# A transformer tower on one core: the attention stage as one unrolled block with the output rows inside it

**Trace summary.** How to read it: one execution, slowest core, us unless ns; L and a number is a source line. 1 busy time by engine, 2 the same in 40 slices (tenths; PEclk the granted TensorE clock), 3 DMA queues, 4 the chain that set the end, 5 groups by cost and what they waited for, 6 DMA issues and landing times. The chain is left out here.

```text
span 4608.6 us, 57967 instructions
## 1 busy us (share of the span) xinstructions
PE 3623.8 (79%) x15458; PEld 2173.9 (47%) x15459; DVE 2330.3 (51%) x6780; ACT 1307.3 (28%) x2624; POOL 1253.4 (27%) x2191
## 2 busy tenths in 40 slices
PE   7788888887679789997697595698579659588767
PEld 5255555555534445554344263222434435356445
DVE  0599999997266311113363223475466311278232
ACT  1333333333225211111352111365225212211222
POOL 0388888887021100000211102100021110266000
PEclk9788888888789889998798697799789879799889
DMA  2333333331122010000220401211032030100000
GB/s 92 101 72 71 68 71 69 74 74 37 32 88 77 6 42 21 20 0 26 83 75 13 175 28 44 82 57 33 24 88 77 4 138 23 37 6 0 20 20 19
DMA packets 116692, 240.59 MB, mean 52 GB/s; under 512 B 18195, under 2 KB 83093, under 8 KB 111893
## 3 DMA queue, kind: packets, MB, share of 16 engines
q1 hardware_dynamic: 95556, 200.71, 16.3%
q10 hardware_dynamic: 17874, 29.40, 1.8%
q0 software_dynamic: 3072, 8.39, 0.5%
HBM read 194.41 MB, written 42.21 MB: 51 GB/s over the span
## 5 line engine op out<-in xcount | busy, mean ns | idle before, releaser
L1278 DVE TENSOR_REDUCE sm_MX<-sm_at 128x1 f32<-128x512 f32 (+3 forms) x784 | 487.8, 654 | 227.1 <-PE sm_at L1157 159.4
L597 PEld LDWEIGHTS cell_so<-cell_SQ,cell_ident 128*128 128x128 f32 x2048 | 427.9, 221 | 135.7 <-issue 110.6
L609 PE MATMUL cell_kb<-KN,cell_sel 128*128 128x512 f32 x512 | 344.3, 761 | 181.8 <-DVE cell_T L640 177.4
L597 PE MATMUL cell_so<-cell_SQ,cell_ident 128*128 128x128 f32 x2048 | 479.3, 396 | 5.5 <-POOL cell_SQ L709 5.5
L687 ACT ACTIVATE cell_S<-cell_T 128x128 f32<-128x128 f32 x1024 | 283.7, 277 | 643.1 <-DVE cell_T L647 638.4
L718 POOL TENSOR_TENSOR cell_BS<-cell_S,BT 128x128 f32<-128x128 f32 x1024 | 415.8, 406 | 176.6 <-ACT cell_S L687 116.3
L1260 ACT ACTIVATE sm_EX<-sm_bt 128x1024 f32<-128x1024 f32 (+2 forms) x416 | 371.3, 921 | 271.0 <-PE sm_bt L1176 198.5
L1606 PE MATMUL ex_first<-XT,ex_w 128*128 x896 | 407.5, 599 | 26.4 <-DMA ex_w<-in_e_w 14.3
L1153 PE MATMUL sm_at<-sm_KS,sm_QS 96*128 96x512 bf16 (+3 forms) x1024 | 304.2, 347 | 124.6 <-DMA sm_KS<-split_k 96.9
L219 POOL TENSOR_TENSOR Y<-H,Y 128x1024 f32<-128x1024 f32 x33 | 87.1, 2666 | 1141.9 <-POOLq L1572 828.8
L647 DVE TENSOR_TENSOR cell_T<-cell_BS,cell_T 128x128 f32<-128x128 f32 x1024 | 297.4, 290 | 24.2 <-POOL cell_BS L718 6.1
(11 more groups left out here) (351 smaller groups left out, 5424.1 us busy)
## 6 DMA issues: line engine op xcount, KB each, us to landing
cell_QB<-queries SPq DMA_DIRECT2D x64, 512.0 KB, 7.7
Y<-queries SPq DMA_DIRECT2D x64, 512.0 KB, 8.5
sp_w<-in_e_w ACTq DMA_DIRECT2D x28, 1024.0 KB, 12.8
split_q<-hd_parts SPq DMA_DIRECT2D x96, 128.0 KB
split_k<-hd_parts SPq DMA_DIRECT2D x96, 128.0 KB
sm_QS<-split_q SPq DMA_DIRECT2D x64, 192.0 KB
sm_KS<-split_k SPq DMA_DIRECT2D x64, 192.0 KB
ex_w<-in_e_w SPq DMA_DIRECT2D x12, 768.0 KB, 6.8
```

Of the source, the lines that this page charges most:

```text
L597: mm = pe.matmul(so3, ident[:], SQ[(i - 1) % 2][:, :, :, j], start=(j == 0), stop=(j == HD - 1))
L609: pe.matmul(kb[g % 4][:], sel[i % 2][:], KN[:, 2 * pp:2 * pp + 2, :], start=True, stop=True).then_inc(kb_ready, 1)
L1278: dve.tensor_reduce(MX[hg % 2][:, qt, heads[0]:heads[-1] + 1], at[(NA * hg + i) % 2][:, 0:len(heads) * n] .rearrange("p (h k) -> p h k", k=n),
```

**Old kernel.**

- time, median of 3 runs: 4608.37 us (4606.01 to 4611.33)
- profiled execution: 4610.56 us, span 4608.6 us
- TensorE matmul busy: 3623.8 us, 79%
- VectorE busy: 2330.3 us, 51%
- ScalarE busy: 1307.3 us, 28%
- GpSimd busy: 1253.4 us, 27%
- mean granted TensorE clock: 0.874 of full speed

**Reference program.**

```python
q = q * cos + _rotate_half(q) * sin          # first and fourth attention
k = k * cos + _rotate_half(k) * sin
scores = einsum('bqhd,bkhd->bhqk', q, k) / sqrt(16)
scores = where(causal, scores, -1e30)         # not in the third attention
y = einsum('bhqk,bkhd->bqhd', softmax(scores), v).reshape(B, T, 256) @ wo
```

**Patch.** The three blocks become one, fully unrolled over sequences and units. The pieces of the diff that matter:

- Projections are unrolled; TensorE reads X itself where it read a copy of it (XS) for v. F and R have two buffers each where they had four. The loads of the parts of the first two units stand between the stores of the later sequences (`k == 6`, `k == 8`).
- Both score passes have three PSUM banks of 512 columns; before, the first pass had two of 512 and the second two of 1024. The exponential is taken in steps of at most 512 columns, 11 in a causal unit (6 before) and 16 in the other (8 before).
- ScalarE copies the weighed values out, where VectorE did.
- The row sums of a unit go to DRAM and back by DMA, spread over 32 rows each on the way; VectorE inverts this 128x512 tile, and GpSimd multiplies it into the unit's result. The spreading matmul is gone.
- An output row tile (`out_rows`) is multiplied eight units behind, at the end of a unit; eight of the sixteen are left for after the last unit.

```diff
-        at = [s.ps(f"at{i}", [P, T]) for i in range(2)]
-        bt = [s.ps(f"bt{i}", [P, 2 * T]) for i in range(2)]
+        at = [s.ps(f"at{i}", [P, T]) for i in range(3)]
+        bt = [s.ps(f"bt{i}", [P, T]) for i in range(3)]
...
+                def share(k):
+
+                    if 0 <= k - 2 < U:
+                        u = k - 2
+                        sp.wait_ge(ao_ready, u + 1)
+                        if u >= 2:
+                            sp.wait_ge(share_spread[u % 2], 16 * (u // 2))
+                        sp.dma_start(share_d[u % 2], AO[AD:P:Q4, u % NG, u // NG * T:(u // NG + 1) * T]) \
+                            .then_inc(share_stored[u % 2], 16)
+                    if 0 <= k - 3 < U:
+                        u = k - 3
+                        sp.wait_ge(share_stored[u % 2], 16 * (u // 2 + 1))
+                        if u >= 2:
+                            sp.wait_ge(ao_scaled, u - 1)
+                        sp.dma_start(RB[u % 2][:], share_d[u % 2].unsqueeze(1).to_broadcast([AG, Q4, T])) \
+                            .then_inc(share_spread[u % 2], 16)
...
-                load(0, 0)
-                load(0, 1)
+                for k in range(4 * B):
+                    store(k)
+                    if k == 6:
+                        load(0, 0)
+                    if k == 8:
+                        load(0, 1)
                 units(sp, turn)
+                for k in range(U, U + 3):
+                    share(k)
...
+                def scale(u):
+                    if u < 0:
+                        return
+
+                    pool.wait_ge(inverted, u + 1)
+                    part = AO[:, u % NG, u // NG * T:(u // NG + 1) * T]
+                    pool.tensor_tensor(part, part, RB[u % 2][:], ALU.mult).then_inc(ao_scaled, 1)
...
-                    bank = at[(NA * hg + i) % 2]
-                    if not (isinstance(index, int) and index < 2):
-
-                        pe.wait_ge(a_max, index - 1)
+                    bank = at[index % 3]
+                    if index >= 3:
+
+                        pe.wait_ge(a_max, index - 2)
...
+                    out_rows(NG * b + hg - LAG)
+
+                def out_rows(n):
+                    if n < 0:
+                        return
+                    b = n // TB
+                    if n % TB == 0:
+                        pe.wait_ge(ao_scaled, NG * (b + 1))
+                    pe.wait_ge(mt_ready, min(n + LAG + 2, U))
+                    if n:
+                        pe.wait_ge(y_copied, n)
+                    for g in range(NG):
+                        mm = pe.matmul(yp, AO[:, g, n * P:(n + 1) * P], wo[:, g, :],
+                                       start=(g == 0), stop=(g == NG - 1))
+                    mm.then_inc(y_mm, 1)
...
+                def copy_out(u):
+                    act.wait_ge(pv_mm, TB * (u + 1))
+                    act.activation(AO[:, u % NG, u // NG * T:(u // NG + 1) * T], pv[:], ACT.Copy).then_inc(ao_ready, 1)
...
                 def turn(b, hg):
                     ahead = after(b, hg, 2)
                     if ahead:
 
-                        dve.wait_ge(max_split, NG * ahead[0] + ahead[1] + 1)
+                        dve.wait_ge(max_split, NG * ahead[0] + ahead[1] - 1)
                     for i in range(NA):
-                        if i == NA - TAIL // 2:
-                            copy_out(b, hg)
+                        if i == NA // 2:
+                            invert(NG * b + hg - 3)
                         if ahead:
                             maxima(*ahead, i)
 
+                def invert(u):
+                    if u < 0:
+                        return
+                    dve.wait_ge(share_spread[u % 2], 16 * (u // 2 + 1))
+                    dve.reciprocal(RB[u % 2][:], RB[u % 2][:]).then_inc(inverted, 1)
...
+                for n in range(U - LAG, U):
+                    out_rows(n)
```

More of the change, by code:

```diff
@@ L813, with stage_attention @@
 MAX_ROWS = slice(QK_ROWS, QK_ROWS + NP)
-def stage_heads(nc, X, V, split_d, w, bias_cols, v_bias, rope):
+def stage_attention(nc, X, Y, V, ident_d, split_d, share_d, w, bias_cols, v_bias, causal, rope=None, out_bias=None):
     turned = rope is not None
[L822 to L972, removed]
@@ L975, in stage_softmax @@
-def stage_softmax(nc, V, AO, split_d, ident_d, causal):
+    n_load = 2 + turned
+    tiles = [(n, half) for half in range(2) for n in range(2)]
+    LAG = 8
     if causal:
@@ L984, in stage_softmax @@
         a_steps += [(qt, range(h, h + 1)) for qt in (2, 3) for h in range(AG)]
-        b_steps = [(0, range(0, 2)), (0, range(2, 4)), (1, range(0, 2)), (1, range(2, 4)),
-                   (2, range(0, 4)), (3, range(0, 4))]
+        b_steps = [(kt, range(h, h + 1)) for kt in (0, 1) for h in range(AG)]
+        b_steps += [(2, range(0, 2)), (2, range(2, 4)), (3, range(0, 4))]
     else:
         a_steps = [(qt, range(h, h + 1)) for qt in range(TB) for h in range(AG)]
-        b_steps = [(kt, range(h, h + 2)) for kt in range(TB) for h in (0, 2)]
+        b_steps = [(kt, range(h, h + 1)) for kt in range(TB) for h in range(AG)]
     NA, NB = len(a_steps), len(b_steps)
@@ L998, in stage_softmax @@
     with ExitStack() as stack:
-        s = Space(nc, stack, "sm" + str(nc.next_id()))
+        s = Space(nc, stack, "at" + str(nc.next_id()))
+        AO = s.sb("AO", [P, NG, B * T])
+        if V is None:
+            V = s.sb("V", [P, NT, D])
+        wo = w["o"]
+        bc = s.sb("bc", [P, 4])
+        bv = s.sb("bv", [P, D])
+        cs = s.sb("cs", [P, 2, T]) if turned else None
+        RA = [s.sb(f"RA{i}", [P, T]) for i in range(2)] if turned else None
+        RS = [s.sb(f"RS{i}", [P, T]) for i in range(2)] if turned else None
+        F = [s.sb(f"F{i}", [P, T]) for i in range(2)]
+        R = [s.sb(f"R{i}", [P, T]) for i in range(2)]
+        parts = [s.sb(f"parts{i}", [P, NP, T], BF16) for i in range(4)]
         ident = s.sb("ident", [P, P])
@@ L1010, in stage_softmax @@
         MT = [s.sb(f"MT{i}", [AG * NP, T], BF16) for i in range(2)]
-        EX = s.sb("EX", [P, TB, AG, T])
-        at = [s.ps(f"at{i}", [P, T]) for i in range(2)]
-        bt = [s.ps(f"bt{i}", [P, 2 * T]) for i in range(2)]
+        EX = [s.sb(f"EX{kt}", [P, AG, T - q0[kt]]) for kt in range(TB)]
+        at = [s.ps(f"at{i}", [P, T]) for i in range(3)]
+        bt = [s.ps(f"bt{i}", [P, T]) for i in range(3)]
         pv = s.ps("pv", [P, T])
-        mt = s.ps("mt", [P, TB, P], BF16)
-        loaded = s.sem("loaded")
+        my = s.ps("my", [P, 2, D])
+        mt = my[:, 1, :].bitcast(BF16).rearrange("p (j t) -> p j t", t=P)
+        yp = my[:, 0, :]
+        pj = [(at[0], at[1]), (bt[0], bt[1])]
+        vb = [at[2][:].rearrange("p (j d) -> p j d", d=D), bt[2][:].rearrange("p (j d) -> p j d", d=D)]
+        RB = F
+        U = B * NG
+        loaded = s.sem("loaded")
+        inverted = s.sem("inverted")
+        share_stored = [s.sem(f"share_stored{i}") for i in range(2)]
+        share_spread = [s.sem(f"share_spread{i}") for i in range(2)]
+        ao_scaled = s.sem("ao_scaled")
+        y_mm = s.sem("y_mm")
+        y_copied = s.sem("y_copied")
+        bo_loaded = s.sem("bo_loaded")
+        w_loaded = s.sem("w_loaded")
+        p_mm = s.sem("p_mm")
+        p_free = s.sem("p_free")
+        rotated = s.sem("rotated")
+        f_ready = s.sem("f_ready")
+        high_ready = s.sem("high_ready")
+        rest_ready = s.sem("rest_ready")
+        mid_ready = s.sem("mid_ready")
+        low_ready = s.sem("low_ready")
+        stored = [s.sem(f"stored{i}") for i in range(4)]
+        v_mm = s.sem("v_mm")
+        v_copied = s.sem("v_copied")
         identb_ready = s.sem("identb_ready")
@@ L1040, in units @@
         def units(eng, turn):
-            with eng.Fori(0, B - 1) as b:
+            for b in range(B):
                 for hg in range(NG):
                     turn(b, hg)
-            for hg in range(NG):
-                turn(B - 1, hg)
         drawn_all, masks_drawn = [], []
@@ L1052, in load @@
                 def load(b, hg):
-                    sp.wait_ge(b_mm, NB * (NG * b + hg + 1))
+                    u = NG * b + hg
+                    if u >= 4:
+                        sp.wait_ge(b_mm, NB * (u - 3))
+                    if hg < 2:
+                        for i in range(4):
+                            sp.wait_ge(stored[i], 16 * NP * (b + 1))
                     row = 0
@@ L1058, in load @@
                         heads = slice(hg % 2 * AG, (hg % 2 + 1) * AG)
-                        q, k = (split_d[n][ds(b, 1), hg // 2, :, :, heads, :] for n in range(2))
+                        q, k = (split_d[n][b:b + 1, hg // 2, :, :, heads, :] for n in range(2))
                         sp.dma_start(QS[hg][rows, :, :],
@@ L1068, in maxima @@
                 def maxima(b, hg):
-                    sp.wait_ge(mt_ready, NG * b + hg + 2)
+                    sp.wait_ge(mt_ready, NG * b + hg + 1)
```

(198 more changed lines are left out.)

93 lines of the change are left out of this document (3 added, 90 removed).

**After the run.** Faster: a run takes 2.6% less time than it did.

The changed kernel takes 4490.24 us (median of 4 runs, 4484.16 to 4495.67) against 4609.85 us for the kernel before in the same comparison: a ratio of 0.9741, 95% interval 0.9725 to 0.9758. It is 120 us faster.

The account below looks back on a forecast made before the run. TensorE was taken to set the pace in the units. Per attention, 55 us saved around them less 13 us of inversion stall gives 42; four make 168, so 4608 - 168 = 4440 us, range 4380 to 4505.

Parts of the forecast that it names:

- TensorE sets the pace of the units: In the softmax units TensorE was taken as the bound: busy 76 of 80 us at full clock, VectorE 55.
- The gain outside the inversion: Around the units, where TensorE waits or runs half-empty, the change was to save 55 us an attention.
- early keys and the clock after them: Start of an attention: loads made during the projections remove the key wait and half-clock first passes, 28 us.
- barriers and copies: Barriers, the copy of X and loop turns were to give some 8 us an attention.
- the output block: End of an attention, 58 us: eight row tiles move into units (14 us), 25 us stay at the end, saving 19.
- An output row in a unit: Each of the sixteen output row tiles was taken to cost 1.8 us; eight of them move into the units.
- The stall by the inversion: In each unit, about 3.5 us of inversion amid the maxima, partly hidden by three banks: 0.8 us stall, 13 an attention.
- Both engines are nearly full: In the units, VectorE's maxima plus inversion come to 10.5 us, 14 in the third attention, nearly filling VectorE and TensorE.
- The way to the slower side: All inversions exposed, 224 us, plus 96 us waiting for spread sums, against 220 saved: 4708 us; slower had chance 0.05.

**Why the prediction was right in direction and range, and which step missed.**

The forecast was 4440 us within 4380 to 4505; the kernel went from 4610 to 4490 us. The gain forecast was 168 us, the gain measured 120.

**The main cause.** Joining the three blocks, loading the first keys early and giving both score passes three PSUM banks takes work and waits off TensorE; with the inversion cut to 16 of 512 columns the kernel took 4375 us, 235 us less than before. The full inversion on VectorE, once in each of the 64 units, gives 115 us of this back. Both together are the measured 120 us. Of the 235 us, two parts were measured by themselves: the early loads with 39 us (with the full inversion), and the new banks with their shorter exponential steps with 48 us (with the short one). The remaining 148 us go with the joined blocks and the smaller output block, by subtraction only.

**TensorE sets the pace of the units: right.** It was busy 76 of 80 us at full clock before. Without the long inversion it is busy 43.4 of 44 us in units with output rows. What stands in TensorE's way, or adds to it, sets the unit.

**The gain outside the inversion: right in sum, wrong in its parts, and so in part luck.** The forecast had 28 us an attention for early keys and the clock after them, 8 for barriers and copies, and 19 net for the output block: 55, or 220 for four; 235 were measured without the long inversion. But the early loads were sized at 112 us for four attentions, and putting them back behind the last store cost only 39 us. The wait of 17.7 us for keys did return, yet the start grew by only 7 us in the second attention, by 6 in the third and by 15 to 16 us in the turned ones: a part of TensorE's wait lies over other waits that have to be sat out as well, as the 6.7 us for the last values. The new banks had no term of their own in this sum: with the short inversion they and the shorter steps are worth 48 us (a causal unit of 9.5 us in place of 10.3). An output row in a unit, sized at 1.8 us, cost 2.0 to 2.1. The loads brought 73 us less than forecast and everything else 88 us more, and the two errors nearly cancel.

**The stall by the inversion: this step missed.** The forecast said that three banks hide part of the 3.5 us and that 0.8 us of stall a unit remains, 13 us an attention, some 52 us in all. It is 115 us, 1.8 us a unit. The length was right: 3.34 us. The banks were also rightly named as a help: with the old banks and steps the same inversion costs 179 us. Two things were underrated. While TensorE waits for a free bank, none of its other matmuls run: it was busy 0.38 of the 2 us below in which it stopped. And a stop of 1.6 us is in some units followed by a stretch at lower clock. The changed kernel's timeline shows the sequence: VectorE inverts from 2358.0 to 2361.3 us,

```profile
2358.02 3.34 DVE L1331 RECIPROCAL at_F<-at_F 128x512 f32<-128x512 f32 x1
2361.28 2.15 DVE L1307 TENSOR_REDUCE at_MX<-at_at 128x1 f32<-128x384 f32 x4
```

TensorE goes two steps on and stops for 1.62 us, and its score matmul of 512 columns then takes 0.61 us where it took 0.38,

```profile
2359.77 0.38 PE L1094 MATMUL at_at<-at_KS,at_QS 96*128 96x512 bf16 x1
...
2361.84 0.39 PE L1094 MATMUL at_at<-at_KS,at_QS 96*128 96x512 bf16 x1 [1.62 <-DVE at_MX L1307]
...
2363.65 0.61 PE L1094 MATMUL at_at<-at_KS,at_QS 96*128 96x512 bf16 x1
```

and in stretches of 2 us (busy PE, PEld, DVE, ACT, POOL, then the granted clock, DMA share, GB/s) the clock falls for about 4 us:

```profile
2360.00:2362.00 2.00, 0.38 (x3) 0.11 (x2) 2.00 (x3) 0.34 (x1) 0.00 (x0) 1.00 0.33 108
2362.00:2364.00 2.00, 2.00 (x19) 0.73 (x18) 1.43 (x3) 0.00 (x0) 0.06 (x1) 0.54 0.61 180
2364.00:2366.00 2.00, 2.00 (x8) 1.49 (x7) 1.29 (x2) 0.00 (x0) 0.34 (x1) 0.60 0.33 88
2366.00:2368.00 2.00, 2.00 (x16) 1.42 (x15) 0.00 (x0) 0.60 (x2) 1.32 (x5) 1.00 0.21 74
```

4 us at a mean of 0.57 do the work of 2.3, so 1.7 us are lost beside the 1.62 of the wait: 3.3 us. That unit took 14.95 us, and a unit with an output row and the short inversion 11.6, so the two agree. In the next unit the same stop of 1.6 us left the clock at 1.00, and that unit took 13.4 us.

Over the whole changed kernel TensorE stops 44 times for more than 1 us for maxima, 11 times an attention, for 1.6 us in the causal ones and 1.75 us in the third. After 20 of these stops the clock of the next 4 us (counted from half a us after the stop) is 0.50 to 0.71, in the mean 0.61, and after 24 it is 1.00; 9 of the 20 lie in the third attention. That gives an estimate of the whole: TensorE's waits for maxima are 77.3 us, and 1.2 us with the short inversion, so 76 us are waits; and 20 times 4 us at 0.61 lose some 31 us. The sum, 107 us, is close to the 115 us measured and to the 108 us between the spans of the two profiled executions.

The Trainium skill, page "TensorE: Matmul & The Clock Gate", section "What's actually happening", names the two levels as 1.2 and 2.4 GHz, set by how busy TensorE has been; the rows agree, with 1.00 before the stop and, after it, stretches at about half of that in which the matmul of 512 columns is 1.6 times as long.

**"Both engines are nearly full": right as a count, wrong as a reason.** With the inversion in four pieces of 932 ns between the maxima, the inversions took VectorE longer (233 against 214 us) and the kernel took 4396 us, 95 us less. In a stretch of four such units VectorE was busy 40.9 of 44 us, and TensorE's clock was 1.00; its waits for maxima were 4.8 us in the whole kernel. So 95 of the 115 us are the price of one long instruction in that place, and 20 us at most that of the amount. The Trainium skill, page "Perfetto Trace Analysis", section "Optimizing Scalar/DVE Operations", says that where VectorE isn't saturated but causes bubbles elsewhere, "breaking up instructions may allow work to be completed sooner"; this run agrees, with VectorE busy 93% of the stretch.

**The way to the slower side.** The forecast's case for a slower kernel needed every inversion exposed in full and 1.5 us a unit of waiting for the spread sums. VectorE's waits for them are 71.5 us in all; in the second attention three waits make up 15.8 us, and all three lie behind the last maxima, so there the round trip by DMA is hidden in the units.

**What to carry to other kernels.**

A slower engine that feeds the pacing one through a few buffers must be judged by its longest single instruction against what the buffers bridge, not by its busy share; cut a long instruction into pieces between the short ones first, and then count the banks. The worth of a buffer and the cost of a long instruction behind it do not add: here three banks a pass, with the shorter steps that go with them, were worth 48 us without the block and 112 us with it. And the wait that a profile puts before the first work of a stage can be more than what an earlier load brings, since other waits lie under it: with the first loads put back behind the last store, waits of 71.6 us for keys came back and the kernel took 39 us longer.

**What the runs showed of the hardware.**

- VectorE's reciprocal of fp32 took 246 ns for 16 columns, 932 for 128, 1753 for 256 and 3342 for 512, some 6.2 ns a column from 16 to 512, while a maximum over up to 512 columns took about 650 ns in the mean. The Trainium skill, page "VectorE: DVE Perf Modes", section "First, the fixed hardware budget", describes the reciprocal as an iterated division with a repeat count of 8; the runs show its price a column and not its steps.
- A stop of TensorE of 1.62 us, in a unit in which it was otherwise busy nearly throughout, was followed by about 4 us at a granted clock of 0.54 to 0.60, and the same stop one unit later was not (1.00 from 2372 to 2386 us). Of the 44 stops for maxima of 1.6 to 1.75 us in the changed kernel 20 were followed by a lower clock. It is not bound to waits for maxima: with the inversion in four pieces, a stop of 1.43 us for keys was followed by 2 us at 0.74 and 2 us at 0.50, and that unit took 12.7 us where its neighbours took 10.4 and 11.6. What decides whether the clock falls was not tried.
